# Rank-to-expert products of the first half moved to GpSimd and ScalarE, and the search of all four tiles put first

### Which function is being tuned?

```python
# x: [8, 512, 128]; first a gated linear recurrence is added to x (unchanged here), then
q = (q - mean) * rsqrt(var + eps) * bn_gamma + bn_beta     # q = layernorm(x) @ w_q, over all tokens
sim = einsum('pbnhd,hkpd->pbnhk', q, keys)                 # 2 axes, 8 heads, 32 keys
sx, ix = top_k(sim[0], 8); sy, iy = top_k(sim[1], 8)
all_scores = sx[..., :, None] + sy[..., None, :]           # 64 pairs a head
all_indices = ix[..., :, None] * 32 + iy[..., None, :]
scores, pk = top_k(all_scores, 8)
indices = take_along_axis(all_indices, pk)                 # 8 of 1024 experts a head
h = gelu(einsum('bnd,bnhkd->bnhk', x, down_embed[indices]))
out = einsum('bnhk,bnhkd->bnd', softmax(scores) * h, up_embed[indices])
```

### What was edited?

For half 0 the comparison of a winner's rank with the 20 pair numbers is now a subtraction over 20 x 8 x 8 elements on POOL (`places_apart`), a square and a relu(1 - d) over as many on ACT (`hits`), and a product with the expert numbers over as many on POOL (`expert_products`), for each of the two tiles; its three buffers lie in the memory of `wq_sb`. DVE no longer does half 0's comparisons; it searches all four tiles, with half 0's softmax sums ahead of tile 3's pair search, then does half 1's comparisons, and then both halves' one-hot work. X is written in two blocks of 64 tokens. Half 1 now uses the same two 16-column products as half 0, and the joins on ACT and DVE and POOL's share of the gelu products are gone. ACT builds 2 rows of X in half 0 and 5 in half 1 instead of 3 and 3, and `rowid` in three doubling steps instead of seven single ones.

```diff
@@ -197,8 +200,11 @@
             colid = a("colid", [P, HALVES, P, CC], F16)
             whi = a("whi", [P, HALVES, P, CC], F16)
             wlo = a("wlo", [P, HALVES, P, CC], F16)
+            scratch = wq_sb[:, :].bitcast(F16)
+            apart, squared, hit = (scratch[:, i * NP * H * TOP:(i + 1) * NP * H * TOP].rearrange("p (c h k) -> p c h k", c=NP, h=H)
+                                   for i in range(3))
+            place = scratch[:, 3 * NP * H * TOP:3 * NP * H * TOP + H * TOP].rearrange("p (h k) -> p h k", h=H)
             distance = a("distance", [P, 2, P, RC], F16)
-            joint = wq_sb[:, :].rearrange("p (b y) -> p b y", b=NB)
             out_sb = bias[:, 0:SEQ]
             wg = gelu
 
...
@@ -246,7 +251,8 @@
         RATE_STEPS, TABLE_STEPS = 4, 10
         WARM = 14
         EARLY = 3
-        ACT_ROWS = 3, 3
+        ACT_ROWS = 2, 5
+        ROW_BLOCKS = slice(0, P // 2), slice(P // 2, P)
...
@@ -430,10 +428,13 @@
 
                 def slots(m):
 
-                    pe.wait_ge(eprod_done, 2 * m + 1)
+                    if m == 0:
+                        pe.wait_ge(eprod_pool, 2)
+                    else:
+                        pe.wait_ge(eprod_last, 1)
                     for c in range(NP):
-                        if c == NP - LATE_PAIRS:
-                            pe.wait_ge(eprod_done, 2 * m + 2)
+                        if m and c == NP - LATE_PAIRS:
+                            pe.wait_ge(eprod_last, 2)
                         ins = pe.matmul(number_p[m][:, 0:P], eprod[:, m, c, :, :].rearrange("p m k -> p (m k)"), ident_h[:, :],
                                         start=(c == 0), stop=(c == NP - 1))
                     ins.then_inc(numbers_mm, 1)
@@ -444,21 +445,12 @@
 
                     return X[:, m, t, :, :].rearrange("p i j -> p (i j)")
 
-                def expert_weights(b):
+                def expert_weights(m, b):
 
                     for t in range(b * TB, (b + 1) * TB):
                         o = w_p[b][:, (t % TB) * 2 * LO:(t % TB + 1) * 2 * LO]
-                        pe.matmul(o, hot(0, t), Yw[:, 0, t, 0, :], start=True, stop=False)
-                        ins = pe.matmul(o, hot(0, t), Yw[:, 0, t, 1, :], start=False, stop=True)
-                    ins.then_inc(w_mm, 1)
-
-                def expert_weights_apart(b):
-
-
-                    after(pe, summed, b - len(apart_p) + 1)
-                    for t in range(b * TS, (b + 1) * TS):
-                        o = apart_p[b % len(apart_p)][:, (t % TS) * 4 * LO:(t % TS + 1) * 4 * LO]
-                        ins = pe.matmul(o.rearrange("p (h y) -> p h y", h=2), hot(1, t), Yw[:, 1, t, :, :], start=True, stop=True)
+                        pe.matmul(o, hot(m, t), Yw[:, m, t, 0, :], start=True, stop=False)
+                        ins = pe.matmul(o, hot(m, t), Yw[:, m, t, 1, :], start=False, stop=True)
                     ins.then_inc(w_mm, 1)
 
                 def up_range(m, t):
@@ -472,11 +464,7 @@
 
                 def model_width(m, b0, b1):
 
-                    if m == 0:
-                        pe.wait_ge(weighted, b1)
-                    else:
-                        pe.wait_ge(weighted_pool, b1 // 2)
-                        pe.wait_ge(weighted, NB + b1 // 2)
+                    pe.wait_ge(weighted, m * NB + b1)
                     t = slice(b0 * TB, b1 * TB)
                     for l in range(LO):
                         ins = pe.matmul(up_range(m, t), up_sb[:, l, :], halves(wg)[m][:, l, :, t], start=False, stop=(b1 == NB and l == LO - 1))
@@ -486,21 +474,24 @@
                 pe.wait_ge(sim_done, CHUNKS + TILES - 1)
                 pe.wait_ge(g_done, LO)
                 slots(0)
-                pe.wait_ge(built, 1)
-                pe.wait_ge(act_rows, 1)
-                for b in range(NB):
-                    expert_weights(b)
                 slots(1)
+
+                def half_weights(m):
+
+                    for n in range(2):
+                        pe.wait_ge(built, 2 * m + 1 + n)
+                        pe.wait_ge(act_rows, 2 * m + 1 + n)
+                        for b in range(n * NB // 2, (n + 1) * NB // 2):
+                            expert_weights(m, b)
+
+                half_weights(0)
                 residual(0)
-                model_width(0, 0, NB)
                 residual(1)
-                pe.wait_ge(built, 2)
-                pe.wait_ge(act_rows, 2)
-                pe.wait_ge(weighted, NB)
-                for b in range(P // TS):
-                    expert_weights_apart(b)
-                for b in range(0, NB, 2):
-                    model_width(1, b, b + 2)
+                for m in range(HALVES):
+                    for b in range(0, NB, 2):
+                        model_width(m, b, b + 2)
+                    if m == 0:
+                        half_weights(1)
 
             @block.scalar
             def _(act):
@@ -597,15 +588,30 @@
                     act.activation(idx[:, c // 2, 0, h, :], bidx[:, c, 0, :, :], ACT.Copy, scale=float(NK))
                     act.activation(idx[:, c // 2, 1, h, :], bidx[:, c, 1, :, :], ACT.Identity, bias=low_off[:, 0:1]).then_inc(idx_done, 1)
 
+                chain = Chain(act, act_chain)
+
+                def place_numbers(c):
+
+                    act.wait_ge(ranked, c + 1)
+                    after(act, apart_done, c)
+                    act.copy(place[:, :, :], posu[:, c // 2, c % 2 * H:(c % 2 + 1) * H, :]).then_inc(place_done, 1)
+
+                def hits(c):
+
+                    act.wait_ge(apart_done, c + 1)
+                    after(act, eprod_pool, c)
+                    chain.wait(chain.done(act.activation(squared[:, :, :, :], apart[:, :, :, :], ACT.Square)))
+                    act.activation(hit[:, :, :, :], squared[:, :, :, :], ACT.Relu, bias=ones[:, 0:1], scale=-1.0).then_inc(hit_done, 1)
+
                 for c in range(1, TILES):
                     if c == TILES - 1:
                         pair_parts(0)
                     keep_similarities(c)
+                    if c == TILES - 1:
+                        place_numbers(0)
                     if c < TILES - 1:
                         experts(EARLY + c - 1)
 
-
-                chain = Chain(act, act_chain)
 
                 def exponentials(m):
                     act.wait_ge(gap_done, m + 1)
@@ -622,52 +628,54 @@
                     act.wait_ge(wslot_mm, m + 1)
                     act.activation(whi[:, m, :, :], W_.unsqueeze(2).to_broadcast([P, P, CC]), ACT.Copy, scale=WSCALE)
                     act.activation(slot[:, m, 2, :], W_, ACT.Copy, scale=WSCALE).then_inc(slot_split, 1)
-                    for j in range(1, RC):
-                        ins = act.activation(rowid[:, m, :, j], slot[:, m, 0, :], ACT.Identity, bias=unrow[:, j:j + 1])
-                    ins.then_inc(rows_done, 1)
+                    chain.wait(chain.done(act.activation(rowid[:, m, :, 1], slot[:, m, 0, :], ACT.Identity, bias=unrow[:, 1:2])))
+                    chain.wait(chain.done(act.activation(rowid[:, m, :, 2:4], rowid[:, m, :, 0:2], ACT.Identity, bias=two_less[:, 0:1])))
+                    act.activation(rowid[:, m, :, 4:8], rowid[:, m, :, 0:4], ACT.Identity, bias=four_less[:, 0:1]).then_inc(rows_done, 1)
 
                 def rows(m):
 
                     act.wait_ge(rows_done, 2 * m + 2)
-                    Xc = X[:, m, :, :, :].rearrange("p t i j -> p i t j")
                     known, placed = [], []
-                    for n in range(ACT_ROWS[m] + 1):
-                        i = RS - ACT_ROWS[m] + n
-                        if n < ACT_ROWS[m]:
+                    work = [(t, i) for t in ROW_BLOCKS for i in range(RS - ACT_ROWS[m], RS)]
+                    for n in range(len(work) + 1):
+                        if n < len(work):
+                            t, i = work[n]
                             if n >= 2:
-                                chain.wait(placed[n - 2])
-                            known.append(chain.done(act.activation(distance[:, n % 2, :, :], rowid[:, m, :, :], ACT.Square,
+                                act.wait_ge(*placed[n - 2])
+                            known.append(chain.done(act.activation(distance[:, n % 2, t, :], rowid[:, m, t, :], ACT.Square,
                                                                    bias=neg_row[:, i:i + 1])))
                         if n:
+                            t, i = work[n - 1]
                             chain.wait(known[n - 1])
-                            ins = act.activation(Xc[:, i - 1], distance[:, (n - 1) % 2, :, :], ACT.Relu, bias=ones[:, 0:1], scale=-1.0)
-                            if n < ACT_ROWS[m]:
-                                placed.append(chain.done(ins))
-                    ins.then_inc(act_rows, 1)
+                            ins = act.activation(X[:, m, t, i, :], distance[:, (n - 1) % 2, t, :], ACT.Relu, bias=ones[:, 0:1], scale=-1.0)
+                            if i < RS - 1:
```

(157 more changed lines are left out.)

### Where does the old version spend its time?

How to read it: one execution, slowest core, us unless ns; L and a number is a source line. 1 busy time by engine, 2 the same in 40 slices (tenths; PEclk the granted TensorE clock), 3 DMA queues, 4 the chain that set the end, 5 groups by cost and what they waited for, 6 DMA issues and landing times.

```text
span 152.5 us, 2891 instructions; the slowest of 8 cores (147.3 to 152.5 us)
## 1 busy us (share of the span) xinstructions
PE 110.5 (72%) x900; PEld 83.1 (54%) x900; DVE 118.6 (78%) x628; ACT 80.7 (53%) x162; POOL 80.4 (53%) x156
## 2 busy tenths in 40 slices
PE   2927988984998989989799999715002988703793
PEld 2924346724773947766599844214002987603792
DVE  2493478998879588985576399999999999992960
ACT  3046576515876653727502324735998106998601
POOL 5176196799999979199445097461101512000540
PEclk9995599999999999999999569965555557995559
DMA  8699980000000000000000000000000000000000
GB/s 109 174 338 319 325 290 0 0 4 2 0 2 0 0 0 4 2 0 0 0 4 0 0 2 0 0 2 0 0 0 0 6 4 6 0 0 19 20 0 34
DMA packets 2175, 6.36 MB, mean 42 GB/s; under 512 B 240, under 2 KB 624, under 8 KB 1776
## 3 DMA queue, kind: packets, MB, share of 16 engines
q1 hardware_dynamic: 2160, 6.18, 13.9%
HBM read 5.92 MB, written 0.26 MB: 41 GB/s over the span
## 4 chain that ended last, share of the span: by engine, by line
DVE 41%; POOL 23%; PE 22%; ACT 5%; issue 4%; DMA 3%; SPq 0%; POOLq 0%; DVEq 0%
POOL rs L696 8%; DVE bidx L1009 7%; DVE X L1073 6%; POOL pin L722 4%; POOL nm L694 4%; PE bank L482 4%; DVE eprod L1043 4%; POOL gcos L729 4%; DVE best L1002 3%; DVE posu L1024 3%; DMA x_sb<-x 3%; DVE state L920 2%; POOL sh L697 2%; PE pair_bank L289 2%; PE bank L395 2%
## 5 line engine op out<-in xcount | busy, mean ns | idle before, releaser
L696 POOL TENSOR_TENSOR rs<-ve,half_pow 128x4 f32<-128x4 f32 (+1 forms) x17 | 17.1, 1007 | 0.0
L521 ACT ACTIVATE xn<-x_sb,sh,rs 128x128 f32<-128x128 f32 x28 | 11.6, 483 | 10.2 <-POOL sh L697 9.6
L511 ACT ACTIVATE xn<-x_sb,sh,rs 128x128 f32<-128x128 f32 x30 | 12.4, 485 | 7.7 <-POOL sh L697 7.7
L920 DVE TENSOR_TENSOR_SCAN state<-decay,pin 128x512 f32<-128x512 f32 x8 | 9.8, 1225 | 6.3 <-POOL pin L722 5.5
L864 DVE BATCH_NORM_STATS2 st<-x_sb 128x6 f32<-128x128 f32 x56 | 12.1, 279 | 2.5 <-DMA x_sb<-x 2.3
L729 POOL TENSOR_TENSOR gcos<-state,table 128x512 f32<-128x512 f32 x8 | 11.2, 1394 | 4.5 <-DVE state L920 4.4
L302 PE MATMUL bank<-scan_sb,gcos 128*128 128x128 f32 x64 | 12.6, 279 | 1.2 <-POOL gcos L729 1.1
L325 PEld LDWEIGHTS bank<-xn 128*128 128x128 f32 x64 | 7.8, 190 | 10.0 <-ACT xn L521 9.1
L325 PE MATMUL bank<-xn 128*128 128x129 f32 x64 | 9.1, 285 | 5.0 <-ACT xn L521 4.3
L904 DVE TENSOR_TENSOR rot<-pair_bank,table 128x1024 f32<-128x1024 f32 x8 | 9.7, 1213 | 4.0 <-PE pair_bank L290 4.0
L451 PE MATMUL pair_bank<-Yw,X 128*128 128x16 f16 x64 | 3.5, 174 | 12.4 <-ACT X L643 12.4
(11 more groups left out here) (171 smaller groups left out, 330.9 us busy)
## 6 DMA issues: line engine op xcount, KB each, us to landing
x_sb<-x SPq DMA_DIRECT2D x8, 256.0 KB, 7.5
key_sb<-key_w SPq DMA_DIRECT2D x1, 1296.0 KB, 11.3
wq_sb<-query_w SPq DMA_DIRECT2D x1, 1024.0 KB, 13.7
expert_sb<-expert_w SPq DMA_DIRECT2D x1, 1024.0 KB, 15.5
scan_sb<-scan_w SPq DMA_DIRECT2D x1, 320.0 KB, 6.3
out_dram<-bias SPq DMA_DIRECT2D x2, 128.0 KB, 1.8
small<-small_w SPq DMA_DIRECT2D x1, 65.0 KB, 1.9
```

The lines of the kernel that those rows point to most:

```text
L511: ins = act.activation(xn1[:, g % 2, c * P:(c + 1) * P], tile(g, c), ACT.Identity, scale=rs1[:, g, c:c + 1], bias=sh1[:, g, c:c + 1])
L696: chain.wait(chain.done(pool.tensor_tensor(rs[:, g, c], ve[:, g, c], half_pow[:, c], ALU.pow)))
L920: dve.tensor_tensor_scan(out=state[:, g % 2, :], data0=decay[:, g % 2, :], data1=pin[:, g % 2, :], initial=0.0, op0=ALU.mult, op1=ALU.add) ...
```

### What were the times without the change?

| what | value |
|---|---|
| time, median of 3 runs | 153.9 us (152.78 to 154.37) |
| the profiled execution: its time | 154.28 us |
| its span, slowest core (core 2) | 152.5 us |
| spans of the 8 cores | 147.3 to 152.5 us |
| DVE busy | 118.6 us, 78% |
| PE busy | 110.5 us, 72% |
| ACT busy | 80.7 us, 53% |
| POOL busy | 80.4 us, 53% |
| granted TensorE clock, medians of the dies | 0.848 and 0.848 |

### Did it help?

The kernel now needs 1.3% more time.

| | time, us | to the kernel before, with 95% interval |
|---|---|---|
| before | 153.3 median of 9 (152.78 to 154.57) | |
| after | 155.5 median of 9 (154.65 to 162.17) | 1.0132 [1.0083, 1.0181] |

The change makes the kernel 1.3% slower. In some executions of a kernel the cores of one half of the chip take over 1% longer at a lower granted clock; such times, here 162.17 and 155.51 us, stand in the medians and in no ratio. The profiled execution after took 156.47 us, and its slowest core had a span of 154.7 us, against 154.28 us and 152.5 us before.

A forecast was written before the change was run, and what follows sets the result against it. It took DVE's chain, then PE's products and up-projection, as the bound: DVE's one-hot work to 143.5 us, products about 142 to 149, up-projection to 153.5 instead of 149.9, about 3 us longer, so 156.8 us, range 151.8 to 160.0.

The forecast's parts named there:

- the engine that ends the kernel: End of the kernel: PE, with the last up-projection queued behind all of half 1's products, ending near 153.5 us.
- The last step: Final sum: PE's up-projection ending near 153.5 instead of 149.9 us, taken as about 3 us longer, giving 156.8 us.
- The doubled products at 26.6 ns each, 6.8 us for the half: Half 1 on PE: two products per token at 26.6 ns each, 6.8 us, from about 142 to 149 us.
- DVE waits 4.6 us for POOL and ACT: After tile 3's key search, done at 108.5 us, DVE waits 4.6 us for half 0's sums, ready at 113.
- DVE's one-hot work ends at 143.5 us: Both halves' one-hot work on DVE, after comparisons ending at 119.6 us, ends at 143.5 us, against 137.8 before.
- The products start at about 142 us, when DVE's X lets them: Half 1's products on PE run from about 142 to 149 us, with DVE's one-hot work ending at 143.5.
- The last up-projection takes 3.5 to 5.6 us: Kernel's end on PE: up-projection queued behind half 1's products, 3.5 to 5.6 us, ending near 153.5 us.
- The other side: Strongest way to a faster kernel: shorter POOL steps, DVE ending near 139.5, PE at full clock; 151.5 us, faster's chance 0.24.

### Why was the prediction right, and which of its steps missed?

The forecast was 156.8 us, slower than before; measured were 155.5 us and 1.3% slower. The direction, the engine that ends the kernel and the cost of the doubled products are right. Several terms on the way were not, and they partly cancel: on the slowest core the products started 2.8 us earlier than forecast, and the up-projection behind them (`model_width`) took some 1.7 us longer than the middle of its forecast, so the end of PE's work, at 152.1 instead of 153.5 us, is nearer than the steps to it. That much of it is luck. The last step was added up short as well: 153.5 instead of 149.9 us is 3.6 us and not 3, which would have made 157.5 us.

**The main cause, as measured.** Half 1's token products were doubled from 128 to 256 when the joins were taken out. They took 6.8 us (median of the cores) instead of 3.6, while the joins had cost 1.0 us. Nothing hides the difference: in the changed kernel PE has no wait over 0.2 us from half 0's first product, at 125.2 us on the slowest core, to the end of the last up-projection at 152.1 us. With only the low-part products left out of the changed kernel, and nothing else touched, the time fell to 151.8 us, below the 152.74 us of the kernel before on the same chip. With the joins alone taken out of the kernel before, so that it too had 256 products, the stretch from a core's first key search to its end grew by 1.9 us.

**The doubled products at 26.6 ns each, 6.8 us for the half.** Right. They took 6.8 us (median of the cores), and the clock hardly matters to them: 6.8 us at a granted 0.84 in the changed kernel, 7.0 us at 0.50 in the kernel before with the joins taken out. The Trainium skill, page "TensorE: Matmul & The Clock Gate", section "Part 1: The HAM clock gate (the "warmup" mystery)", says that the time from start to start never drops below about 25 ns however few columns there are; the traces agree, with 26.7 ns from start to start at a granted 0.50, for 16 and for 32 columns, and 25.0 to 25.5 ns at 1.0 where PE had no wait. So one product of 32 columns costs what one of 16 does, and two of 16 cost double.

**DVE waits 4.6 us for POOL and ACT.** Mis-sized: it waited 1.9 us, and 0.8 us more for the candidates of the last comparisons. The mechanism was there, but POOL's steps on 1280 elements took 2.33 and 2.60 us, not 3.0, and a square with its relu 2.65 us, not 2.8, so that half 0's exponentials were there at 111.0 us and not at 113. The Trainium skill, "GPSIMD Engine Reference", section "3.1 Elementwise — side-by-side cycle accounting", gives about 2.6 cycles an element for two inputs, at the 1.2 GHz of its "1. Specifications"; by that page I estimate 2.8 us for 1280 elements. The measured 2.33 and 2.60 us lie under it.

**DVE's one-hot work ends at 143.5 us.** Missed by 4 us: the last X ended at 139.6 us on the slowest core, against 137.8 before. Half of that was gained by the end of the comparisons, at 117.6 instead of 119.6 us. The loss of DVE's own part was 1.0 us at the median, not 5.7 us. Its waits of 2.7 us ate most of the 3.1 us of comparisons saved, and X in 50 instructions of 512 elements took 10.2 us, where 26 of 1024 had taken 8.7 us (two runs of 5.7 and 4.5 us against two of 4.37). Those two terms are nearly the whole account. And DVE's late end was not what made the kernel slow: with half 0's comparisons put back on DVE, so that POOL's and ACT's chain was gone, the time was still 1.2% above before.

**The products start at about 142 us, when DVE's X lets them.** Wrong in the path, and so in the size: they started at 139.2 us, and DVE did not hold them. The first of X's two blocks for half 1 was ready at 137.3 us. PE's own queue held them, which the forecast left out: half 0's products began at 125.2 us, behind DVE's late X for half 0, then came the residual and half 0's up-projection, which ended at 139.3 us. That one took 5.3 us at a granted 0.67, where the slowest core of the kernel before had done it in 3.7 us at 1.0, in 16 products of 256 columns instead of 32 of 128. That shape is not the reason, as 32 of 128 took 3.8 us at 1.0 in the last up-projection of the kernel with wide products set between the narrow ones.

**The last up-projection takes 3.5 to 5.6 us.** Missed: 6.3 us on the slowest core, 6.2 us at the median. On every core the granted clock fell to 0.5 while PE was busy without a gap on 16-column products. With 16 products of 512 columns set between them it stayed at 1.0 on every core, and the up-projection took 3.8 us. This ate part of what the earlier start had won.

**The other side, with POOL near 2 us a step, DVE's wait at 2 us and a full clock at the end, 151.5 us.** Half of it came true: POOL took 2.33 us, the wait was 1.9 us, DVE ended at 139.6 us. The full clock did not: it was 0.58 in the last up-projection. But it would not have been enough: with the 3.8 us that the up-projection took at 1.0 I estimate 2.4 us less than the measured 155.5, which is 153.1 us. The forecast had tied this case to DVE's end, and DVE's end no longer set the kernel's.

**Where the gain went.** What else the change brought, the order of the work, the two token blocks of X, `rowid` in three steps and the other split of ACT's rows, is together a gain: with the 32-column products and their joins put back, and half 0's comparisons back on DVE, the kernel took 151.8 us, 0.9905 [0.9870, 0.9940] of the kernel before. The chain of POOL and ACT and the doubled products together turned 1% of gain into 1.3% of loss. Neither shows its price alone: with the 32-column products alone put back the time was 1.0069 of before, with the comparisons alone put back 1.0122. Without the doubled products ACT's late rows hold the end, and without ACT's load the doubled products do. Of the 2.0 us by which the last stretch was shorter with both put back than with the products alone, 0.9 us are the up-projection, at a granted 0.69 instead of 0.61. The forecast put no gain on these other parts as a whole, though its start of the products ahead of the end of X counts on the blocks. In the changed kernel the products start 2.0 us before ACT's last row. How the gain divides among the four parts no run shows.

What stays open: why the kernel before without its joins took 4.5 to 5.4 us more, where its last stretch grew by only 1.9 us; two times are too few for it. And the changed kernel took about 2 us more where this stretch grew by 1.0 us. The other 1 us lies ahead of it or in how the cores' starts and ends fall together, and no run places it.

### What carries over to other kernels?

Count products, not columns, when they are narrow: a join saved on VectorE and ScalarE was worth 1.0 us and the second product per token cost 3.2 us. Work moved off the busiest engine returns as waits when the new path is serial and meets that engine again; here 2.7 us of 3.1. Where two limits lie side by side, undo both together before calling either of them harmless, for each alone hides behind the other. Ask too what an engine has in its own queue ahead of the work in question: here PE, and not DVE, held the start of half 1's products.

### What did the runs show of the hardware?

TensorE's granted clock fell to its lower level, 1.2 GHz, while the engine was busy 6.60 of 6.60 us, on products of 16 columns. On all eight cores of the changed kernel it fell during half 1's 256 products and stayed low for most of the last up-projection, granted 0.60 at the median; with 16 products of 512 columns strewn in it fell on none until the up-projection was over. A busy engine in the profile was no sign that the clock would hold. Nor did narrow products bring it down each time: with 128 products of 32 columns and no gap between them, where these products and half 0's comparisons on DVE were both put back, it was 1.0 through the products on all eight cores.

A single product of 16 or 32 columns with its own weights came 26.7 ns behind the one before it at a granted 0.50, and 25.0 to 25.5 ns behind it at 1.0. An up-projection of 32 products of 128 columns in fp32 took 3.8 us at a granted 1.0 and 6.2 us at 0.60.
